# A projection's bias product rewritten in bfloat16, and an expert stage's row gathers issued at another place in GpSimd's program

## The chip, the cores and the metric

The kernel runs on one core of a Trainium2 chip. The metric is the device time of one execution in microseconds (us); lower is better. Engines are named as in the profile: PE (TensorE, matmul), PEld (its weight load), DVE (VectorE), ACT (ScalarE), POOL (GpSimd), SP (SyncE, which issues DMAs).

## The reference

The whole model embeds 16 images of 64 patches and 16 texts of 77 tokens (2256 rows of 256 numbers) and puts them through a scan block, a ternary FFN, an attention block and a mixture of experts, each with a layernorm ahead and a residual behind. The change touches the end of the attention block and the mixture of experts:

```
    # attention block, its end
    y = f @ Wo.T + bo
    mu = y.mean(axis=-1, keepdims=True)
    var = jnp.mean((y - mu) ** 2, axis=-1, keepdims=True)
    out = x + ln_w * (y - mu) * jax.lax.rsqrt(var + LN_EPS) + ln_b
...
    # mixture of 8 experts, 2 per row, with a capacity
    capacity = int(CAP_RATIO * N * K / E) + 1
    logits = xf @ router_w.T
    k_probs, k_idx = jax.lax.top_k(jax.nn.softmax(logits, axis=-1), K)
...
    buf = jnp.zeros((E, capacity, H)).at[flat_e, slot].add(dispatched)
    h = jax.nn.silu(jnp.einsum('ech,ehf->ecf', buf, w1))
    out_buf = jnp.einsum('ecf,efh->ech', h, w2)
    pair_out = out_buf[flat_e, slot] * keep[:, None]
    combined = jnp.sum(pair_out.reshape(N, K, H) * k_probs[..., None], axis=1)
    return combined.reshape(B, T, H) + x
```

## The kernel before

The program is a row of stages, one after the other; in each stage every engine has a program of its own, and semaphores join them. The order on an engine is the order in which the code is written. Two stages matter here.

**`finish`** (800 to 924 us). The 2256 rows are 18 tiles of 128 rows, in 6 chunks of 3 tiles. On PE, `project(u)` makes y of a chunk: for each tile two float32 products of 128 rows by 256 columns with Wo (L1497; each shows as two records in the trace) and one product that adds the bias bo (L1499): a row of ones, `one_row`, times the row bo, so that it contracts over one partition only, in float32. `logits(u)` then transposes the normalised rows (L1508) and multiplies by the router (L1515). PE's order is project(0), project(1), and then for u = 0 to 5: project(u + 2), while there is one, and logits(u). On DVE, `projected(u)` takes the statistics of y out of PSUM and centres it (L1591 to L1598), `normed(u)` adds the residual and takes the statistics of the next layernorm (L1606 to L1615), and `parameters(u)` (L1619, L1621) makes that layernorm's scale and shift; POOL makes the inverse roots between them (L1570), and ACT then writes the normalised rows xs (L1548), for which logits(u) waits. DVE's order is projected(0), projected(1), and for each u normed(u), projected(u + 2), parameters(u). So ACT gets the parameters of chunk u only after DVE is through projected(u + 2). At the start of the stage DVE sets constants (L1581 to L1584), and PE waits for three of them (`init`). After the last logits come the routing tables, mainly on DVE.

**`experts`** (924 to 1262 us). An expert has 6 blocks of 120 rows. PE first makes 16 groups of the hidden layer, r = 0 to 15 (128 features by 360 rows, 6 products each, L1714): the first half of an expert, called its h stretch here. After groups 5, 7, 9 and 11 it also transposes a quarter of the next expert's rows (`turn`, L1795). Then it makes 6 tiles of the output, 24 products each (its y stretch). Every float32 operand is split in a high and a low part. ACT writes the activations of a group twice, in full (`hid`, L1848) and as the high part (`hidh`, L1849), and the low part, their difference (`hidden_low`, L1758), is made by POOL for even groups and by DVE for odd ones. `hid` is a ring of four, so ACT can write group r only when the low part of group r - 4 is made:

```
                    act.wait_ge(low_ready[r % 2], FM * e + r // 2 + 1)
                    act.wait_ge(h_ready, NH * e + r + 1)
```

ACT also rounds the next weights (`w2h`, L1853, behind group 2), and DVE makes their low parts (`w_low`: L1905 behind its group 3, L1916 during the y stretch). POOL, besides its eight low parts, scatters the six output tiles (an indirect DMA that adds into DRAM, L1952) and gathers the rows of the expert after the next (six indirect DMAs, L1925). In its program they stand in turns, gather t ahead of scatter t, in the loop over the output tiles:

```
                for t in range(CT):
                    if more(old):
                        gather(source[:, old[1], t:t + 1], old[1], t)
                    pool.wait_ge(out_ready, CT * e + t + 1 + 2)
```

`more` is true for the first six experts: there are no rows to gather behind the eighth. Ahead of its first gather POOL waits for the transposes and pair weights of the expert whose buffer is overwritten, and for a copy of the row numbers, `source`, which DVE makes (L1909) ahead of its output tiles.

Of the kernel before, what the change touches and what calls it, by code (L numbers as in the profile page):

```python
# [23 lines left out]
P = 128  # L24
# [1379 lines left out]
def finish(k, ps, fT):  # L1404
    nc = k.nc
    W = k.weights
    with stage(k) as c:
# [14 lines left out]
        triub, onesb = sb("triu_bf16", [P, P], BF16), sb("ones_bf16", [P, P], BF16)  # L1422
        one_row = sb("one_row", [1, P])
        meta = sb("meta", [P, NT, META])
# [9 lines left out]
        def const(n):  # L1434
# [5 lines left out]

        names = ("consts", "init", "proj", "y", "steps", "hsteps", "var", "rstd", "var2", "rstd2", "params", "xs",
                 "h_out", "turned", "xT", "logits", "dsteps", "diff", "exp", "both", "rank", "meta", "table",
                 "table_out", "picked", "null", "w1_in", "w1_high")
        (consts_in, init, proj, y_ready, steps, hsteps, var, rstd, var2, rstd2, params, xs_ready, h_out, turned,
         xT_ready, logits_ready, dsteps, diff_ready, exp_ready, both_ready, rank_ready, meta_ready, table_ready,
# [42 lines left out]
        def _(pe):  # L1488
            pe.wait_ge(init, 3)

            def project(u):
                if u >= 2:
                    pe.wait_ge(y_ready, TC * (u - 1))
                for j in range(TC):
                    t = TC * u + j
                    for q in range(DM):
                        nc.tensor.matmul(y_bank(u, j), fT[:, q, t * P:t * P + P], W["Wo"][:, q, :],  # L1497
                                         start=(q == 0 and j != 1), stop=False, skip_group_check=True)
                    nc.tensor.matmul(y_bank(u, j), one_row[:], k.row("bo")[0:1, :], start=False, stop=True,  # L1499
                                     skip_group_check=True).then_inc(proj, 1)  # L1500
# [20 lines left out]
            for u in range(NCH):  # L1521
                if u + 2 < NCH:
                    project(u + 2)
                logits(u)
            pe.wait_ge(both_ready, 1)
            before = ps[:, 7, 0:NT * E].rearrange("p (t e) -> p t e", e=E)
# [53 lines left out]
        def _(dve):  # L1580
            nc.vector.memset(one_row[:], 1.0).then_inc(init, 1)  # L1581
            nc.vector.memset(onesb[:], 1.0).then_inc(init, 1)
            nc.vector.tensor_copy(triub[:], k.triu[:]).then_inc(init, 1)
            nc.vector.memset(meta[:], 0.0).then_inc(meta_ready, 1)  # L1584
            s_y, s_h = Steps(dve, steps), Steps(dve, hsteps)

# [131 lines left out]
def experts(k, ps):  # L1718
    nc = k.nc
    with stage(k) as c:  # L1720
# [141 lines left out]
        def _(dve):  # L1862
# [27 lines left out]
            def step(new, old):  # L1890
                if not old:
# [4 lines left out]
                    return  # L1896
                e, n = 2 * old[0] + old[1], old[1]
                for r in range(NH):
                    if r % 2 == 1:
# [7 lines left out]
                dve.wait_ge(out_free, e + 1)  # L1907
                if more(old):
                    nc.vector.tensor_copy(source[:, n], k.pick[:, ds(CT * (e + 2), CT)]).then_inc(source_ready, 1)  # L1909
                for t in range(CT):  # L1910
# [12 lines left out]
        def _(pool):  # L1923
# [8 lines left out]
            def step(new, old):  # L1932
                if not old:
                    return
                e = 2 * old[0] + old[1]
                for r in range(0, NH, 2):
                    hidden_low(pool, nc.gpsimd, e, r)
                if more(old):
# [4 lines left out]
                    pool.wait_ge(source_ready, e + 1)  # L1943
                    k.passed(nc.gpsimd)
                pool.wait_ge(out_free, e + 1)
                k.passed(nc.gpsimd)
                for t in range(CT):
                    if more(old):
                        gather(source[:, old[1], t:t + 1], old[1], t)
                    pool.wait_ge(out_ready, CT * e + t + 1 + 2)  # L1950
# [170 lines left out]
```

## Time and profile before

| | us |
|---|---|
| median of 3 runs (1259.15 to 1264.81) | 1263.02 |
| the profiled execution, its own time | 1264.2 |
| its span in the trace | 1262.4 |
| `finish` | 800.2 to 924.1 |
| `experts` | 924.1 to 1262.4 |
| PE busy | 1037.3 |
| mean granted PE clock, as a share of full speed | 0.884 |

The profile's rows are of one execution. Times in the trace count from the start of the span; the execution's own time is 1.8 us longer than its span. A busy PE is counted at whatever clock it had: at the lower granted clock the same products fill twice the time.

### The profile page before, as it was taken

To read this page: it belongs to the slowest core of one execution; us is meant where nothing else is said; L and a number is where in the kernel's file an instruction comes from. 1 tells how busy PE (TensorE), PEld (TensorE's weight loads), DVE (VectorE), ACT (ScalarE), POOL (GpSimd) and SP (SyncE) were. 2 spreads that over 40 slices of the span, in tenths; PEclk is the share of its full clock that TensorE was granted. 3 is DMA by queue.
4 is the path that set the end of the run, shared out by engine and by line. 5 is a ranking of instruction groups with operands and counts; after the bars stand their busy time and mean duration, and the time that the engine had idled before them with its cause. 6 is when DMAs were issued, how large, how long until landed. Compare 5 with 4: busy or idle time off the path is not lost. (4 is left out here: it accounts for less than half of the span.)

```text
span 1262.4 us, 17951 instructions
## 1 busy us (share of the span) xinstructions
PE 1037.3 (82%) x5451; PEld 800.0 (63%) x5452; DVE 713.6 (57%) x1557; ACT 572.8 (45%) x888; POOL 496.5 (39%) x408
## 2 busy tenths in 40 slices
PE   6959958983677794999999999878439899999996
PEld 2537736662344563777777776545329888988886
DVE  1556874555797433777777777242544554455541
ACT  1337972223676233566566665021405543435441
POOL 7020004431000435456556563010045667666653
PEclk9959988996898896999999999655559999999998
DMA  9300000000000016334543550101231443333422
GB/s 323 133 0 1 0 1 1 0 1 0 1 0 0 26 48 114 44 59 53 75 69 52 66 75 1 38 32 44 77 114 50 103 110 71 82 96 99 106 25 24
DMA packets 49694, 69.79 MB, mean 55 GB/s; under 512 B 10236, under 2 KB 41878, under 8 KB 47222
## 3 DMA queue, kind: packets, MB, share of 16 engines
q1 hardware_dynamic: 39542, 55.03, 18.5%
q0 software_dynamic: 10112, 14.27, 6.8%
q8 instruction: 20, 0.33, 0.1%
q14 instruction: 20, 0.16, 0.0%
HBM read 56.26 MB, written 13.01 MB: 55 GB/s over the span
## 5 line engine op out<-in xcount | busy, mean ns | idle before, releaser
L1248 PE MATMUL ps<-s_exp_and_cauchy,s_value_blocks 128*128 128x282 f32 x576 | 160.9, 417 | 3.3 <-issue 3.3
L1848 ACT ACTIVATE s_hidden<-ps 128x360 f32<-128x360 f32 x128 | 60.4, 472 | 162.0 <-PE ps L1714 149.5
L1216 POOL TENSOR_TENSOR s_value_blocks<-s_values,s_head_sum 128x1024 f32<-128x1024 f32 x32 | 75.6, 2363 | 134.2 <-PE ps L1280 128.6
L1248 PEld LDWEIGHTS ps<-s_exp_and_cauchy,s_value_blocks 128*128 128x128 f32 x576 | 103.9, 193 | 26.2 <-issue 3.9
L1714 PE MATMUL ps<-s_w_high,s_hidden_low 128*120 128x256 f32 x384 | 107.7, 281 | 0.0
L1714 PE MATMUL ps<-s_w_low,s_hidden_high 128*120 128x256 f32 x384 | 107.5, 280 | 0.0
L1714 PE MATMUL ps<-s_w_high,s_hidden_high 128*120 128x256 f32 x384 | 107.4, 280 | 0.0
L1714 PE MATMUL ps<-s_xT_high,expert_w_high 128*128 128x360 f32 x256 | 92.3, 361 | 15.5 <-ACT s_hidden_high L1849 14.2
L1758 POOL TENSOR_TENSOR s_hidden_low<-s_hidden,s_hidden_high 128x360 fp32r<-128x360 f32 x64 | 74.0, 1214 | 64.1 <-ACT s_hidden_high L1849 63.4
L1758 DVE TENSOR_TENSOR s_hidden_low<-s_hidden,s_hidden_high 128x360 fp32r<-128x360 f32 x64 | 55.3, 864 | 71.1 <-ACT s_hidden_high L1849 71.0
L1236 PE MATMUL ps<-qT,s_key_blocks 128*128 (+1 forms) x576 | 83.7, 303 | 9.8 <-POOL s_key_blocks L1207 9.8
L1952 POOL DMA_INDIRECT out_dram<-s_out,s_out_row x48 | 78.7, 1639 | 31.1 <-DVE s_out L1912 17.4
L1236 PEld LDWEIGHTS ps<-qT,s_key_blocks 128*128 128x128 f32 x576 | 76.8, 203 | 21.8 <-issue 21.8
L1323 ACT ACTIVATE s_ln_cauchy<-s_abs,vecs_sb 128x1269 f32<-128x1269 f32 x32 | 43.4, 1356 | 94.2 <-DVE s_abs L1370 85.3
L1714 PE MATMUL ps<-s_xT_low,expert_w_high 128*128 128x360 f32 x256 | 85.6, 334 | 0.0
L1714 PE MATMUL ps<-s_xT_high,s_w_low 128*128 128x360 f32 x256 | 85.6, 334 | 0.0
L1205 POOL TENSOR_TENSOR s_key_blocks<-kT,s_head_sum 128x1024 f32<-128x1024 f32 x32 | 71.1, 2221 | 14.6 <-DMA s_head_sum<-in_head_sum_dram 14.6
L1912 DVE TENSOR_SCALAR s_out<-ps,s_pair_weight 120x256 f32<-120x256 f32 x48 | 23.2, 484 | 88.7 <-PE ps L1714 87.7
L1367 DVE TENSOR_REDUCE s_max<-ps 128x141 bf16<-128x1269 f32 x32 | 47.4, 1482 | 44.9 <-PE ps L1236 44.9
L1714 PEld LDWEIGHTS ps<-s_w_high,s_hidden_low 128*120 128x120 f32 x384 | 69.8, 182 | 0.0
L1714 PEld LDWEIGHTS ps<-s_w_high,s_hidden_high 128*120 128x120 f32 x384 | 69.7, 181 | 0.0
L1714 PEld LDWEIGHTS ps<-s_w_low,s_hidden_high 128*120 128x120 f32 x384 | 69.6, 181 | 0.0
(296 smaller groups left out, 2444.3 us busy)
## 6 DMA issues: line engine op xcount, KB each, us to landing
s_values<-values SPq DMA_DIRECT2D x128, 128.0 KB, 3.8
expert_w<-in_w_dram SPq DMA_DIRECT2D x8, 1024.0 KB, 5.0
s_w<-in_w_dram SPq DMA_DIRECT2D x8, 1024.0 KB, 4.9
patches<-in_patches_dram SPq DMA_DIRECT2D x2, 1536.0 KB, 12.9
values<-s_v SPq DMA_DIRECT2D x6, 384.0 KB, 2.5
token_rows<-s_x SPq DMA_DIRECT2D x6, 384.0 KB, 2.6
out_dram<-H SPq DMA_DIRECT2D x6, 384.0 KB
s_values<-values SPq DMA_DIRECT2D x128, 16.0 KB, 3.8
```

Source lines behind the costliest of these rows:

```text
L1205: nc.gpsimd.tensor_tensor(out[:, 0:nk], over_heads(kT[:, n, ds(L * b, nk * DH)]).to_broadcast([P, nk, HG, DH]), mask.to_broadcast([P, nk, ...
L1216: nc.gpsimd.tensor_tensor(vb[:, n, 0:NKC - 1, :], v8[:, slot, 0:NKC - 1, cols], same_head, ALU.mult).then_inc(vb_ready, 1)
L1236: last = nc.tensor.matmul(bank(n, j), kb[:, n, j, :], qT[:, n, ds(L * b, L)], start=(j % KB == 0), stop=False, skip_group_check=True)
L1248: nc.tensor.matmul(o_pw, vb[:, n, j, :], pw[:, n, j, :], start=(j == 0), stop=(j == NKC - 1), skip_group_check=True)
L1323: nc.scalar.activation(w[:], a[:, n], ACT.Square, bias=k.vec("beta", n)).then_inc(sq_ready, 1)
L1367: nc.vector.tensor_reduce(mx[:], src, AX.XY, ALU.max).then_inc(max_ready, 1)
L1714: last = nc.tensor.matmul(out, left[x], right[y], start=(first and r == 0), stop=(final and r == 2))
L1758: raw.tensor_tensor(hidl[:, f, cols], hid[:, r % RING, :], hidh[:, f, cols].bitcast(F32), ALU.subtract).then_inc(low_ready[r % 2], 1)
L1848: nc.scalar.activation(hid[:, r % RING, :], ps[:, 2 + r % 2, 0:HC], ACT.Silu)
L1912: nc.vector.tensor_scalar(out[:, t, :], ps[0:CR, 4 + t % 2, 0:D], weight[:, n, t:t + 1], None, ALU.mult).then_inc(out_ready, 1)
L1952: nc.gpsimd.indirect_dma_start(k.out, bass.IndirectOffsetOnAxis(ap=target[:, old[1], t:t + 1], axis=0), out[:, t, :], None, compute_op=ALU ...
```

## The change

It has two parts. In `finish`, DVE splits the bias row in three bfloat16 parts that add up to it exactly, and puts them into rows 0, 32 and 64 of a 128-row tile, `bo_rows`, of zeros. PE adds the bias with one bfloat16 product of a 128x128 tile of ones with `bo_rows`, instead of the float32 product over one partition. PE's first wait is now for these rows (four counts), and the constant `triub` is waited for later, ahead of its own use.

In `experts`, POOL's gathers leave the loop of the scatters: one stands behind each of the low parts of groups 0, 2, 4, 6, 8 and 10. POOL's waits for them move to the start of its step, and DVE's copy of the row numbers to the start of DVE's step.

```diff
@@ finish
-        one_row = sb("one_row", [1, P])
+        bo_left, bo_part = sb("bo_left", [P, 2, D]), sb("bo_part", [P, 3, D], BF16)
+        bo_rows = sb("bo_rows", [P, D], BF16)
...
-            pe.wait_ge(init, 3)
+            pe.wait_ge(init, 4)
...
-                    nc.tensor.matmul(y_bank(u, j), one_row[:], k.row("bo")[0:1, :], start=False, stop=True,
+                    nc.tensor.matmul(y_bank(u, j), onesb[:], bo_rows[:], start=False, stop=True,
                                      skip_group_check=True).then_inc(proj, 1)
...
+            pe.wait_ge(init, 5)
             pe.wait_ge(both_ready, 1)
...
-            nc.vector.memset(one_row[:], 1.0).then_inc(init, 1)
             nc.vector.memset(onesb[:], 1.0).then_inc(init, 1)
+            s_b, s_y, s_h = Steps(dve, bsteps), Steps(dve, steps), Steps(dve, hsteps)
+            s_b(nc.vector.memset(bo_rows[:], 0.0))
+
+            left = k.row("bo")
+            for n in range(3):
+                s_b(nc.vector.tensor_copy(bo_part[:, n, :], left))
+                s_b.wait()
+                if n < 2:
+                    s_b(nc.vector.tensor_tensor(bo_left[:, n, :], left, bo_part[:, n, :], ALU.subtract))
+                    s_b.wait()
+                    left = bo_left[:, n, :]
+                at = 32 * n
+                nc.vector.tensor_copy(bo_rows[at:at + 1, :], bo_part[at:at + 1, n, :]).then_inc(init, 1)
             nc.vector.tensor_copy(triub[:], k.triu[:]).then_inc(init, 1)
@@ experts, DVE
                 e, n = 2 * old[0] + old[1], old[1]
+                if more(old):
+
+                    nc.vector.tensor_copy(source[:, n], k.pick[:, ds(CT * (e + 2), CT)]).then_inc(source_ready, 1)
                 for r in range(NH):
...
-                if more(old):
-                    nc.vector.tensor_copy(source[:, n], k.pick[:, ds(CT * (e + 2), CT)]).then_inc(source_ready, 1)
@@ experts, POOL
-                for r in range(0, NH, 2):
-                    hidden_low(pool, nc.gpsimd, e, r)
                 if more(old):
                     pool.wait_ge(turned, 4 * e + 4)
...
+                for r in range(0, NH, 2):
+                    hidden_low(pool, nc.gpsimd, e, r)
+                    if more(old) and r // 2 < CT:
+                        gather(source[:, old[1], r // 2:r // 2 + 1], old[1], r // 2)
...
                 for t in range(CT):
-                    if more(old):
-                        gather(source[:, old[1], t:t + 1], old[1], t)
                     pool.wait_ge(out_ready, CT * e + t + 1 + 2)
```

DVE's program at the start of `finish`, before, up to the statistics of the first tile (`s_triu_bf` is `triub`, `s_ones_bf` is `onesb`, `s_stats` the statistics that projected(0) takes):

```order
L1581 MEMSET s_one_row 1x128
L1582 MEMSET s_ones_bf 128x128
L1583 CAST s_triu_bf<-triu_sb 128x128
L1584 MEMSET s_meta 128x72
L1591 BN_STATS s_stats<-ps 128x6 x3
```

And now (`s_bo_part` holds the bfloat16 parts, `s_bo_left` what a part leaves over, `rows_sb` the row bo):

```order
L1583 MEMSET s_ones_bf 128x128
L1585 MEMSET s_bo_rows 128x128
L1589 CAST s_bo_part<-rows_sb 128x256
L1592 TENSOR_TENSOR s_bo_left<-rows_sb,s_bo_part 128x256
L1596 COPY s_bo_rows<-s_bo_part 1x256
L1589 CAST s_bo_part<-s_bo_left 128x256
L1592 TENSOR_TENSOR s_bo_left<-s_bo_left,s_bo_part 128x256
...
L1597 CAST s_triu_bf<-triu_sb 128x128
L1598 MEMSET s_meta 128x72
L1604 BN_STATS s_stats<-ps 128x6 x3
```

PE's first product, which waited for the first three rows, now waits for the eight rows from L1589 to the third L1596 (the last three repeat and are left out), and the cast of `triub` has moved behind them.

POOL's program in an expert's step, before, from the end of its low parts into the output loop (`s_rows` are the gathered rows, `out_dram` the scattered output, ISA and REGISTER_ALU rows are waits):

```order
L1758 TENSOR_TENSOR s_hidden_low<-s_hidden,s_hidden_high 128x360
L1939 ISA
L1941 REGISTER_ALU
L1925 DMA s_rows<-token_rows,s_source_row 120x260
L1950 ISA
L1952 DMA out_dram<-s_out,s_out_row 3024x256
L1925 DMA s_rows<-token_rows,s_source_row 120x260
L1950 REGISTER_ALU
L1952 DMA out_dram<-s_out,s_out_row 3024x256
```

And now, from the start of the step, and behind the dots its output loop:

```order
L1953 REGISTER_ALU
L1770 ISA
L1771 TENSOR_TENSOR s_hidden_low<-s_hidden,s_hidden_high 128x360
L1939 DMA s_rows<-token_rows,s_source_row 120x260
L1770 REGISTER_ALU
...
L1964 ISA
L1966 DMA out_dram<-s_out,s_out_row 3024x256
L1964 REGISTER_ALU
L1966 DMA out_dram<-s_out,s_out_row 3024x256
```

The gathers moved from the loop of the scatters, which is now scatters alone, to behind six of the eight low parts.

## Rows read from the trace of the kernel before

**Rows 1.** The page, part 2: the granted clock in 40 slices.

```profile
PEclk9959988996898896999999999655559999999998
```

**Rows 2.** Timeline of `finish`, one chunk: start, duration, engine, operation [idle before].

```profile
837.17 2.06 PE L1497 MATMUL ps<-Wo_sb,fT 128*128 128x256 f32 x4
839.15 1.22 PE L1499 MATMUL ps<-rows_sb,s_one_row 1*128 1x256 f32 x2
840.30 2.08 PE L1497 MATMUL ps<-Wo_sb,fT 128*128 128x256 f32 x4
...
846.72 0.43 DVE L1591 BATCH_NORM_STATS2 s_stats<-ps 128x6 f32<-128x256 f32 x1 [2.39 <-PE ps L1499]
...
849.05 1.58 ACT L1548 ACTIVATE s_x<-H,s_minus_mean_rstd,s_h_rstd 128x256 f32<-128x256 f32 x3 [14.52 <-DVE s_one_plus_rstd L1621]
```

**Rows 3.** Timeline, the start of `finish` and ACT's first work there.

```profile
800.59 1.13 PE L1497 MATMUL ps<-Wo_sb,fT 128*128 128x256 f32 x4 [3.25 <-DVE s_triu_bf L1583]
...
830.44 1.58 ACT L1548 ACTIVATE s_x<-H,s_minus_mean_rstd,s_h_rstd 128x256 f32<-128x256 f32 x3 [32.13 <-DVE s_one_plus_rstd L1621]
```

**Rows 4.** Stretches: length, busy us (records) of PE, PEld, DVE, ACT, POOL, clock, DMA.

```profile
40.00:65.00 25.00, 25.00 (x91) 14.61 (x92) 19.54 (x48) 7.21 (x5) 0.00 (x0) 1.00 0.15 55
189.14:194.13 4.99, 4.99 (x12) 3.87 (x12) 0.76 (x2) 0.00 (x0) 1.35 (x2) 0.50 0.01 3
194.13:197.55 3.42, 0.32 (x2) 0.00 (x0) 1.99 (x8) 2.95 (x3) 0.72 (x1) 1.00 0.00 0
200.54:204.38 3.84, 3.84 (x10) 3.04 (x10) 1.44 (x3) 0.00 (x0) 3.61 (x6) 0.50 0.00 0
204.38:210.00 5.62, 5.62 (x20) 3.42 (x18) 4.14 (x13) 1.75 (x3) 2.48 (x4) 1.00 0.00 0
...
801.80:828.00 26.20, 26.20 (x50) 13.70 (x50) 9.20 (x32) 0.00 (x0) 2.56 (x3) 0.50 0.11 40
```

**Rows 5.** Timeline of the ternary FFN: bfloat16 products of this size at clock 0.50.

```profile
405.01 1.89 PE L879 MATMUL ps<-w_down_ternary,s_gqT 128*128 128x256 bf16 x8 [1.12 <-ACT s_gqT L909]
```

**Rows 6.** The cast at L275: its duration in ns (min/median/max), shape.

```profile
L275 DVE CAST ident_bf<-ident_sb x1: 228/228/228, 23.1 to 23.1; 128x128 bf16<-128x128 f32 x1
```

**Rows 7.** A chunk of `finish`, columns as in rows 4.

```profile
849.05:867.72 18.67, 13.60 (x36) 8.72 (x36) 5.74 (x23) 4.04 (x8) 1.70 (x2) 0.50 0.12 42
```

**Rows 8.** Three h stretches, instructions on the transposed rows alone: length, PE, PEld, DVE.

```profile
982.23:1003.96 21.73, 17.59 (x64) 11.40 (x64) 4.23 (x8) 1.00 0.47 129
1020.90:1042.93 22.03, 18.77 (x64) 12.39 (x64) 4.23 (x8) 0.92 0.50 127
...
1214.89:1234.06 19.17, 17.79 (x64) 11.46 (x64) 0.00 (x0) 1.00 0.12 13
```

**Rows 9.** Timeline of POOL, then ACT, then DVE, where the third expert begins.

```profile
1025.34 1.02 POOL L1925 DMA_INDIRECT s_rows<-token_rows,s_source_row  x1 [0.30 <-issue]
1026.67 1.62 POOL L1952 DMA_INDIRECT out_dram<-s_out,s_out_row  x1 [0.30 <-issue]
1027.74 3.64 POOL L1758 TENSOR_TENSOR s_hidden_low<-s_hidden,s_hidden_high 128x360 fp32r<-128x360 f32 x3
...
1029.39 0.47 ACT L1848 ACTIVATE s_hidden<-ps 128x360 f32<-128x360 f32 x1 [1.75 <-POOL s_hidden_low L1758]
...
1023.96 0.53 DVE L1758 TENSOR_TENSOR s_hidden_low<-s_hidden,s_hidden_high 128x360 fp32r<-128x360 f32 x1 [1.82 <-ACT s_hidden_high L1849]
```

**Rows 10.** Timeline of POOL in the h stretch of the last expert.

```profile
1217.48 1.55 POOL L1758 TENSOR_TENSOR s_hidden_low<-s_hidden,s_hidden_high 128x360 fp32r<-128x360 f32 x1
...
1229.52 0.96 POOL L1758 TENSOR_TENSOR s_hidden_low<-s_hidden,s_hidden_high 128x360 fp32r<-128x360 f32 x1 [1.27 <-ACT s_hidden_high L1849]
```

**Rows 11.** Timeline of DVE and POOL in a y stretch.

```profile
1049.18 2.28 DVE L1916 TENSOR_TENSOR s_w_low<-expert_w,expert_w_high 128x2048 fp32r<-128x2048 f32 x1
1049.30 3.06 POOL L1925 DMA_INDIRECT s_rows<-token_rows,s_source_row  x1 [0.30 <-issue]
```

More of the change, by code:

```diff
@@ L1439, in finish @@
         partition, tile_no, valid, trash_row = const(1), const(NT), const(1), const(BLOCKS)[0:CR]
-        names = ("consts", "init", "proj", "y", "steps", "hsteps", "var", "rstd", "var2", "rstd2", "params", "xs",
+        names = ("consts", "init", "proj", "y", "bsteps", "steps", "hsteps", "var", "rstd", "var2", "rstd2", "params", "xs",
                  "h_out", "turned", "xT", "logits", "dsteps", "diff", "exp", "both", "rank", "meta", "table",
                  "table_out", "picked", "null", "w1_in", "w1_high")
-        (consts_in, init, proj, y_ready, steps, hsteps, var, rstd, var2, rstd2, params, xs_ready, h_out, turned,
+        (consts_in, init, proj, y_ready, bsteps, steps, hsteps, var, rstd, var2, rstd2, params, xs_ready, h_out, turned,
          xT_ready, logits_ready, dsteps, diff_ready, exp_ready, both_ready, rank_ready, meta_ready, table_ready,
@@ L1580, in _ @@
         def _(dve):
-            nc.vector.memset(one_row[:], 1.0).then_inc(init, 1)
             nc.vector.memset(onesb[:], 1.0).then_inc(init, 1)
+            s_b, s_y, s_h = Steps(dve, bsteps), Steps(dve, steps), Steps(dve, hsteps)
[10 more added lines that the diff above has]
+                nc.vector.tensor_copy(bo_rows[at:at + 1, :], bo_part[at:at + 1, n, :]).then_inc(init, 1)
             nc.vector.tensor_copy(triub[:], k.triu[:]).then_inc(init, 1)
             nc.vector.memset(meta[:], 0.0).then_inc(meta_ready, 1)
-            s_y, s_h = Steps(dve, steps), Steps(dve, hsteps)
             def projected(u):
```

## The prediction

> **What bounds the kernel now.** I read the page's row of the granted clock first: it is full or near it but for a run of fives, the slices of `finish` [rows 1]. What PE does there, it does at half speed. The timeline of a chunk shows what it is spent on: the four float32 records of a tile take 2.06 us, the next tile's begin 3.13 after them (837.17 to 840.30), so the two records of the one-row bias product cost 1.15 of 3.15, though they contract over a single partition [rows 2]. The last statistics wait for that product, and ACT starts 2.33 us behind them (846.72 to 849.05): bias product, DVE, ACT, then logits is the chain of a chunk. At the stage's start PE waits for DVE's constants, begins at 800.59, and makes nine tiles in a row before ACT's first work at 830.44 [rows 3].
>
> In `experts` I compared the h stretches. Those behind an expert that gathered last 21.73 to 22.03 us (six, mean 21.83), and the last one, behind an expert that gathered nothing, 19.17, though PE is busy as long in it [rows 8]. The timeline says why: POOL is still at gather 1.02 and scatter 1.62, with 0.30 before each, when the new expert has begun; its first low part starts at 1027.74, and ACT waits for it until 1029.39, idle 1.75, PE behind it [rows 9]. A gather and a scatter take 3.24 together, more than PE's output tile (the y stretch from 1003.96 to 1020.90, 16.94, by six is 2.82) [rows 8], so POOL ends each y stretch late.
>
> **The bias product.** 18 times two float32 records leave, and 18 bfloat16 records come. At the lower clock eight bfloat16 products of this size took 1.89, 0.24 each [rows 5]. I take 0.25; the upper bound is a float32 record of the same size, 0.50 (a quarter of 2.00), the lower bound nothing. A tile at the lower clock then takes 2.00 + 0.25 = 2.25 instead of 3.15, three tiles 6.75 instead of 9.45.
>
> The price is DVE's: eight more instructions ahead of PE's first product. A cast of half this size took 0.228 [rows 6], statistics of this size 0.43 [rows 2]; at 0.25 on average this is 2.0 us (0.9 to 3.4 by half the one and the whole of the other). PE would begin at 802.6. What waits behind: all nine tiles, and nothing else that is not waiting for them anyway. The later cast of `triub` is needed only for the ranks, behind the last logits, so it costs nothing.
>
> **The clock.** This is the open term. With the one-row products in between, PE was busy for 26.2 us on end from 801.80, and the clock stayed at 0.50 (1.2 GHz). Elsewhere the same float32 shape, all 128 rows, and no one-row products: busy for 4.99 and for 3.84 us at 0.50, and then 1.00 [rows 4]. Against this stands the first stage, where a mix of the same two kinds kept 1.00 for 25 us: it did not lose a clock that it had. The Trainium skill ("TensorE: Matmul & The Clock Gate", Part 1) says that the clock is raised by how busy the array has been; a stretch that is busy throughout at 0.50 does not bear that out for records alone, and by the rule taken so the new product would change nothing in the clock, which is rival B. I take the dense rows as nearest: the new product fills all 128 rows too, so PE, from 802.6, gets the full clock about 6 us on (1 us more than the longer of the two, as PE comes out of an idle stretch). Three tiles at 2.25 then end near 808.9 (a little faster at the end), and six at half of that with its gaps, 1.15, near 815.9.
>
> Then DVE sets the end of the start. y(0) is ready 2.33 after project(0), at 811.2; project(1) ends at 812.4, y(1) is ready at 814.7; behind it come normed(0), projected(2) and parameters(0), which are one chunk of DVE's work, 5.74 busy [rows 7], with some 0.4 of waits for POOL 6.1: ACT begins near 820.9 instead of 830.44, **-9.5**. If the clock stays low, nine tiles end at 802.6 + 20.3 = 822.9 and ACT begins at 825.2, -5.2.
>
> Three chunks still hold a project in the loop (u = 0, 1, 2; period 18.67). At the lower clock each gains 2.7. PE idles some 4 us in such a chunk, waiting for ACT, so I let the clock fall to 0.50 there, and rise inside the 6.75 us of project, 4.99 in as above; the 1.76 left take half, 5.9 in all: -3.5 each, **-10.6** in all (-8.1 without a rise). The last chunks and the tables hold no bias product: nothing. `finish` together: **-20.1**, or -13.3 without the clock. With 0.50 for the new product and no clock it is -8.8, the lowest.
>
> **The gathers.** POOL's output loop is now scatters alone, 1.62 + 0.30 against PE's 2.82, so POOL is at its first low part in time, as in the last expert, where it began 2.59 us after the h stretch (1217.48 against 1214.89) [rows 8, 10]. In the h stretch POOL has a low part 0.96 [rows 10], 0.30 and a gather 1.02 [rows 9] for each pair of groups, 2.28; PE takes 19.17 / 8 = 2.40 for a pair in the last expert, ACT's rounding of the weights (w2h) included, and a little more with a transpose in it. POOL thus just keeps up. It may also lag: PE's last group needs ACT's group 13 (a bank of two), and the even low part that ACT needs before it is that of group 8. This one is ready at 2.59 + 0.96 + 4 x 2.28 = 12.7 after the start of the stretch, and what comes behind it, two activations of 0.47 on ACT [rows 9] and a pair of groups on PE, needs 0.9 + 2.40, so it could be 3.2 us late before 19.17 is passed. One collision is sure: DVE's w_low stands behind its group 3, in the same stretch; in the y stretch a gather beside such an instruction of 2.28 took 3.06 instead of 1.02 [rows 11]; +2.0 once, which the 3.2 covers. The Trainium skill ("SBUF — State Buffer", Who interferes with whom) has DVE and GpSimd share a pair of ports that one holds for a whole instruction, so that the other waits; the row agrees, 1.02 becoming 3.06. By that rule DVE's odd low parts, 0.53 each [rows 9], would also take turns with the gathers, some +0.5 for each of four pairs, which with the 2.0 passes the 3.2 by 0.8, 5 us in six experts.
>
> So the six experts that gather should need about 19.17, plus four transposes of the next expert that the last one lacks (0.6 together), plus a rest for collisions: 19.9 to 20.1. I take 20.1, -1.7 in each of six stretches, **-10.2**. Bounds: 0 and -2.1. The copy of `source` and POOL's waits, now at the start of the step, follow what DVE has just done (pair weights, at the end of its last step): their cover is the 2.59 us before the first low part. The gathered rows are needed an expert later: nothing.
>
> **Sum.** 1264.2 - 20.1 - 10.2 = 1233.9 on the profiled execution; the median lies 1.2 below that one, so **1233**.
>
> **The rivals.**
> B: the clock does not rise. For it: 26.2 us busy at 0.50; against it the two dense stretches. -13.3 - 10.2: 1239.
>
> C: the gathers are slowed by DVE among the low parts and give back what they gain. The h stretch returns to 21.83 when the low part of group 8 is late by that much: 2.59 + 0.96 + 4 x (1.26 + g) + 2.0 + 0.9 + 2.40 = 21.83, g = 2.0 us for a gather, between the rows' 1.02 and 3.06. -20.1 alone, or a little worse: 1243 to 1245.
>
> D, the other side: every gather in an h stretch takes the 3.06 of rows 11. By the same sum the stretch is 26.1, +4.3 in six, and PE's longer waits cost clock as they do where a stretch shows 0.92 with 1.2 more busy us [rows 8]: +5.5 x 6 = +33, less 20.1 is +13: 1276. It turns the whole into a loss from g = 2.5 on. Against it: DVE has one instruction of 2.28 in the stretch, its others are 0.53.
>
> E: the clock, once up, stays up through the loop, and a chunk with a project costs nearer 11 than 15: 12 us more off, 1221. Against it: PE idles over 4 us in each chunk.
>
> **How the numbers follow.** The likeliest case has 0.57, by itself 1228 to 1240 (prep 0.9 to 3.4, gathers 0 to -2.1 in part); B 0.17, C 0.15, E 0.06, D 0.05. Range 1223 to 1247: it leaves out D, most of E and the ends of C. A measurement of this kernel tells about 0.5%, 6.3 us, from no change. Faster by more than that are all but D and a mixture of B and C with a costly product: 0.91; within it 0.04; slower 0.05.
>
> **What would show it.** The changed kernel's trace: PE's first product at about 802.6; the gap between a tile's float32 groups from 1.15 to 0.25 (half clock); granted clock 1.00 in 809 to 816 (right) or 0.50 (B); ACT's first work in `finish` near 821; chunks with a project near 15.2; h stretches of the six gathering experts near 20, and ACT no longer idle behind POOL's low part at a stretch's start. Wrong would make it: gathers of over 2 us in h stretches, or DVE's low parts growing from 0.53 to over 1.5 beside them.

## The result, and the profile after

The changed kernel takes 1225.02 us (median of 4 runs, 1224.15 to 1225.85) against 1262.74 before: a ratio of 0.9702, 95% interval 0.9684 to 0.9721, so 37.7 us less. 1233 was forecast, with 1223 to 1247 around it. Both parts did what they were forecast to do, and each gave more. Of the four runs of `e2` below, one was slow (1340.46 us at a mean granted clock of 0.778) and its ratio leaves that one out. All stage times below are from single profiled executions; the stage `finish` starts between 797.6 and 800.7 us in them, though nothing ahead of it differs, so its parts are compared from its own start (DVE's first constant).

| from the traces, us | before | after | forecast of the difference |
|---|---|---|---|
| span | 1262.4 | 1224.1 | -30.3 |
| start of `finish` to ACT's first work there | 30.29 | 19.47 | -9.5 |
| the three chunks with a project in the loop | 55.94 | 43.72 | -10.6 |
| h stretch of the first expert, with its own transposes ahead of it | 26.17 | 25.72 | 0 |
| h stretches of experts two to seven, together | 130.98 | 115.55 | -10.2 |
| h stretch of the last expert | 19.17 | 19.19 | 0 |

(Before: 800.15 to 830.44, and on to 886.38; after: 800.71 to 820.18, and on to 863.90. From there to the first expert's h stretch it is 52.74 and 52.73.) The parts sum to -38.9, and the 0.56 by which the stage begins later in the second trace makes -38.3, the difference of the spans.

The page of the changed kernel, the row of the granted clock in 40 slices, which answers to [rows 1]:

```profile
PEclk9969997997699698899999999876558999999998
```

Of the run of a 6 and four fives an 8, a 7, a 6 and two fives are left. The timeline at the start of `finish`, columns as in [rows 3]:

```profile
803.41 2.07 PE L1498 MATMUL ps<-Wo_sb,fT 128*128 128x256 f32 x4 [5.53 <-DVE s_bo_rows L1596]
805.27 0.42 PE L1500 MATMUL ps<-s_bo_rows,s_ones_bf 128*128 128x256 bf16 x1
805.49 1.91 PE L1498 MATMUL ps<-Wo_sb,fT 128*128 128x256 f32 x4
...
810.13 1.03 PE L1498 MATMUL ps<-Wo_sb,fT 128*128 128x256 f32 x4
811.00 0.27 PE L1500 MATMUL ps<-s_bo_rows,s_ones_bf 128*128 128x256 bf16 x1
811.10 1.03 PE L1498 MATMUL ps<-Wo_sb,fT 128*128 128x256 f32 x4
...
820.18 1.58 ACT L1550 ACTIVATE s_x<-H,s_minus_mean_rstd,s_h_rstd 128x256 f32<-128x256 f32 x3 [21.32 <-DVE s_one_plus_rstd L1634]
```

PE starts 2.70 after the stage, behind DVE's copy of the third part of the bias. The first tile takes 2.08 (803.41 to 805.49) and the later ones 0.97 (810.13 to 811.10), since the clock rises in between. The same in stretches (columns as in [rows 4]):

```profile
803.41:808.48 5.07, 5.07 (x13) 3.80 (x14) 1.05 (x4) 0.00 (x0) 0.00 (x0) 0.50 0.40 167
808.50:815.16 6.66, 6.66 (x33) 4.93 (x32) 5.57 (x21) 0.00 (x0) 1.71 (x2) 0.97 0.00 0
821.81:832.99 11.18, 10.21 (x33) 7.77 (x33) 1.87 (x8) 2.44 (x5) 0.85 (x1) 0.51 0.21 72
```

It was at 0.50 for the 5.07 us of the first row and for some 0.4 of the second (0.97 over 6.66), so about 5.5 us after PE's start it was full, where before it stayed at 0.50 for 26.2 [rows 4]. In the first chunk of the loop (third row) it is low again nearly all through. `e1`, `e7` and `e8` below have the same `finish`: ACT's first work there comes 19.45 to 19.49 after the stage's start, and the three chunks take 43.71 to 43.75, so the clock rises at the same places each time. That chunk's timeline, answering to [rows 2]:

```profile
826.89 2.05 PE L1498 MATMUL ps<-Wo_sb,fT 128*128 128x256 f32 x4
828.74 0.42 PE L1500 MATMUL ps<-s_bo_rows,s_ones_bf 128*128 128x256 bf16 x1
828.95 1.91 PE L1498 MATMUL ps<-Wo_sb,fT 128*128 128x256 f32 x4
...
830.87 1.91 PE L1498 MATMUL ps<-Wo_sb,fT 128*128 128x256 f32 x4
```

At the lower clock a tile takes 1.92 (828.95 to 830.87) where it took 3.15 [rows 2]. The three chunks take 15.19, 14.47 and 14.06, so from one to the next the clock rises earlier inside them.

The h stretches of the second, the third and the last expert, columns as in [rows 8]:

```profile
959.30:978.53 19.23, 17.58 (x64) 11.40 (x64) 4.21 (x8) 1.00 0.57 157
995.48:1014.69 19.21, 17.58 (x64) 11.40 (x64) 4.21 (x8) 1.00 0.55 155
1176.53:1195.72 19.19, 17.82 (x64) 11.45 (x64) 0.00 (x0) 1.00 0.12 14
```

Experts two to six need now what the last one needs, though they gather and transpose and it does neither. (The seventh, which transposes and does not gather, takes 19.44.) The timeline inside the third expert's stretch, POOL, then DVE, then ACT:

```profile
1002.10 1.01 POOL L1939 DMA_INDIRECT s_rows<-token_rows,s_source_row  x1 [0.18 <-issue]
1003.12 2.69 POOL L1771 TENSOR_TENSOR s_hidden_low<-s_hidden,s_hidden_high 128x360 fp32r<-128x360 f32 x1
...
1009.34 0.98 POOL L1771 TENSOR_TENSOR s_hidden_low<-s_hidden,s_hidden_high 128x360 fp32r<-128x360 f32 x1
...
1002.70 2.28 DVE L1921 TENSOR_TENSOR s_w_low<-s_w,s_w_high 128x2048 fp32r<-128x2048 f32 x1
...
1009.39 1.33 DVE L1771 TENSOR_TENSOR s_hidden_low<-s_hidden,s_hidden_high 128x360 fp32r<-128x360 f32 x1
...
1011.73 0.47 ACT L1861 ACTIVATE s_hidden<-ps 128x360 f32<-128x360 f32 x1 [0.47 <-PE ps L1727]
```

DVE's w_low does not stretch the gather that was under way at 1002.10, but the low part behind it, to 2.69. The low part of group 8 is ready at 1010.32, and ACT, which needs it at 1011.73, waits for PE, no longer for POOL as in [rows 9]. All instructions of these two lines in the changed kernel (ns, min/median/max):

```profile
L1939 POOL DMA_INDIRECT s_rows<-token_rows,s_source_row x36: 980/1074/1125, 926.1 to 1121.2; - x36
...
L1771 DVE TENSOR_TENSOR s_hidden_low<-s_hidden,s_hidden_high x64: 524/1304/1483, 926.4 to 1196.8; 128x360 fp32r<-128x360 f32 x64
```

No gather comes near 3.06 [rows 11]; it is DVE's low part that pays, 1.30 in the median where it took 0.53 [rows 9]. The long ones begin beside a low part of POOL's (1009.39 beside 1009.34), not beside a gather.

### The profile page after: what moved, and what is told of

It is laid out like the page before. It is cut to its first block and busy times, and to the rows that moved or that the text cites. A ratio compares the mean times of both kernels' runs of the same rounds, so it can differ in the third digit from the quotient of the medians.

```text
span 1224.1 us, 17924 instructions
## 1 busy us (share of the span) xinstructions
PE 1003.5 (82%) x5433; PEld 787.1 (64%) x5434; DVE 720.9 (59%) x1565; ACT 572.8 (47%) x888; POOL 500.7 (41%) x408
## 5 line engine op out<-in xcount | busy, mean ns | idle before, releaser
L1966 POOL DMA_INDIRECT out_dram<-s_out,s_out_row x48 | 85.2, 1775 | 65.3 <-DVE s_out L1926 56.9
L1771 DVE TENSOR_TENSOR s_hidden_low<-s_hidden,s_hidden_high 128x360 fp32r<-128x360 f32 x64 | 66.6, 1041 | 48.4 <-ACT s_hidden_high L1862 48.4
L1771 POOL TENSOR_TENSOR s_hidden_low<-s_hidden,s_hidden_high 128x360 fp32r<-128x360 f32 x64 | 82.3, 1287 | 22.2 <-ACT s_hidden_high L1862 21.3
L1205 POOL TENSOR_TENSOR s_key_blocks<-kT,s_head_sum 128x1024 f32<-128x1024 f32 x32 | 71.1, 2222 | 14.7 <-DMA s_head_sum<-in_head_sum_dram 14.7
```

The costliest lines, as they stand in the source:

```text
L1205: nc.gpsimd.tensor_tensor(out[:, 0:nk], over_heads(kT[:, n, ds(L * b, nk * DH)]).to_broadcast([P, nk, HG, DH]), mask.to_broadcast([P, nk, ...
L1771: raw.tensor_tensor(hidl[:, f, cols], hid[:, r % RING, :], hidh[:, f, cols].bitcast(F32), ALU.subtract).then_inc(low_ready[r % 2], 1)
L1966: nc.gpsimd.indirect_dma_start(k.out, bass.IndirectOffsetOnAxis(ap=target[:, old[1], t:t + 1], axis=0), out[:, t, :], None, compute_op=ALU ...
```

## The experiments

Theory 1 on the bias: the old product cost its own two records and gaps around them, and by filling one row of the array it also kept the clock down. Its rival: the clock went by something else about the product (its type, its length, the gaps). Theory on the gathers: what counts is that they leave the loop of the scatters, where POOL is short of time. Its rivals: their place among the low parts matters, or the gain comes from the copy of the row numbers, which DVE now makes earlier (no run tests this last one).

**The parts alone.** `e1` has the new `finish` and the old `experts`, `e2` the reverse.

> Only the bias part (the whole of the new finish, the experts as before). In the changed kernel finish is 22.5 us shorter, counted to the first expert's h stretch, and the h stretches 15.9 shorter together. If the parts are independent, this gives about 1240 (1262.7 less 22.5), with h stretches still at 21.7 to 22.0. If they help each other through the clock or DMA, it differs by over 3 us.

> Only the gathers part (the experts as changed, finish as before). If the parts are independent: 1262.7 less 15.9, about 1247, with h stretches of 19.2 in the six experts that gather, and finish as before with the granted clock at 0.50. If the gathers' gain needs the other part: nearer 1255.

e1: 1239.3 (ratio 0.9819, 0.9802 to 0.9835), 23.1 less. e2: 1246.6 to 1248.9 (ratio 0.9889, 0.9869 to 0.9909), which is 14.0 of 1262.3. Together 37.1, against 37.7 for both: within the intervals, of some 2 us each, they are independent. The h stretches of e1 (second and third expert), and then those of e2 with the start of its `finish`:

```profile
957.17:978.91 21.74, 17.62 (x64) 11.40 (x64) 4.23 (x8) 1.00 0.48 129
995.86:1017.67 21.81, 18.63 (x64) 12.33 (x64) 4.23 (x8) 0.92 0.49 129
```

```profile
979.80:999.04 19.24, 17.60 (x64) 11.41 (x64) 4.21 (x8) 1.00 0.56 157
1015.99:1035.20 19.21, 17.58 (x64) 11.41 (x64) 4.21 (x8) 1.00 0.54 156
...
799.70:826.00 26.30, 26.30 (x51) 13.83 (x50) 9.20 (x32) 0.00 (x0) 2.56 (x3) 0.50 0.10 39
```

The h stretches follow the gathers alone, the clock of `finish` the bias alone.

**What the clock goes by.** Three forms of the product in the changed kernel. `e3`: float32 over all 128 rows.

```diff
-        bo_left, bo_part = sb("bo_left", [P, 2, D]), sb("bo_part", [P, 3, D], BF16)
-        bo_rows = sb("bo_rows", [P, D], BF16)
+        ones, bo_rows = sb("ones", [P, P]), sb("bo_rows", [P, D])
...
-                    nc.tensor.matmul(y_bank(u, j), onesb[:], bo_rows[:], start=False, stop=True,
+                    nc.tensor.matmul(y_bank(u, j), ones[:], bo_rows[:], start=False, stop=True,
...
```

> The changed kernel, but the bias is one float32 product over all 128 partitions (ones times a tile with bo in row 0 and zeros), still two records. It tells what the clock goes by. Theory 1: the one-row products kept the clock down, by leaving the array almost empty; so here it rises as in the changed kernel, and only the records cost more, 0.85 instead of 0.21 at half clock: first chunk's ACT at about 821, a loop's chunk about 1 to 2 us longer than in the changed kernel, in all about 1229. Theory 2: the fewer or bfloat16 records made the clock rise; then it stays at 0.50 here through the first nine tiles, ACT begins near 826, and the kernel takes about 1237.

`e4`: bfloat16 over one row.

```diff
-                    nc.tensor.matmul(y_bank(u, j), onesb[:], bo_rows[:], start=False, stop=True,
+                    nc.tensor.matmul(y_bank(u, j), onesb[0:1, :], bo_rows[0:1, :], start=False, stop=True,
```

> The changed kernel, but the bfloat16 bias product contracts over row 0 alone, so the two lower parts of the bias are left out. Theory 1 (one-row products keep the clock down): the clock stays at 0.50 for at least longer than 5 us in the first nine tiles, and the time is 1230 or more. Theory 2 (what matters is that the product is bfloat16 and short, the array busy): the same as the changed kernel, 1225.

`e10`: three such products over one row.

```diff
-                    nc.tensor.matmul(y_bank(u, j), onesb[:], bo_rows[:], start=False, stop=True,
-                                     skip_group_check=True).then_inc(proj, 1)
+                    for n in range(3):
+                        last = nc.tensor.matmul(y_bank(u, j), onesb[0:1, :], bo_part[0:1, n, :], start=False,
+                                                stop=(n == 2), skip_group_check=True)
+                    last.then_inc(proj, 1)
```

> The changed kernel with the bias exact as three bfloat16 products over one partition (the three parts, from the tile of the parts). One-row bfloat16 alone let the clock rise after 9 us instead of 5. Theory 1 (an array with one row filled counts little, so the share of time of one-row products decides): they are now about a quarter of a tile's time, nearer to the kernel before (27%) than to one product (9%), and the clock rises later still or never: 1236 or more. Theory 3 (the gaps around a one-row product decide, 0.4 us in each tile whether one product or three): the share of gaps is lower than with one product, the clock rises after 9 us or sooner, 1233.

e3 1226.3 (0.9712, 0.9696 to 0.9728), e4 1231.0 (0.9752, 0.9736 to 0.9769), e10 1243.6 (0.9842, 0.9826 to 0.9858). Stretches of the nine tiles in e3, e4 and e10, in this order:

```profile
801.40:805.30 3.90, 3.90 (x10) 3.18 (x11) 0.11 (x2) 0.00 (x0) 0.00 (x0) 0.57 0.87 290
805.30:815.00 9.70, 9.70 (x45) 8.18 (x43) 7.35 (x25) 0.00 (x0) 1.71 (x2) 1.00 0.01 5
```

```profile
800.73:809.70 8.97, 8.97 (x19) 4.99 (x19) 2.86 (x12) 0.00 (x0) 0.82 (x1) 0.50 0.23 95
809.70:816.38 6.68, 6.68 (x27) 3.94 (x26) 4.70 (x16) 0.00 (x0) 0.89 (x2) 0.99 0.00 0
```

```profile
801.50:826.30 24.80, 24.80 (x63) 13.02 (x63) 9.49 (x34) 0.00 (x0) 2.56 (x3) 0.50 0.08 34
```

Timeline rows of e4, and then of e10, give what a one-row product costs:

```profile
800.73 2.07 PE L1498 MATMUL ps<-Wo_sb,fT 128*128 128x256 f32 x4 [5.53 <-DVE s_bo_rows L1596]
802.74 0.39 PE L1500 MATMUL ps<-s_bo_rows,s_ones_bf 1*128 1x256 bf16 x1
803.06 2.08 PE L1498 MATMUL ps<-Wo_sb,fT 128*128 128x256 f32 x4
```

```profile
801.50 2.08 PE L1498 MATMUL ps<-Wo_sb,fT 128*128 128x256 f32 x4 [5.53 <-DVE s_bo_rows L1598]
...
804.26 2.08 PE L1498 MATMUL ps<-Wo_sb,fT 128*128 128x256 f32 x4
```

A tile is 2.33 long in e4 (800.73 to 803.06) and 2.76 in e10. Full rows in float32 (e3, with a shorter preparation, so that PE starts 0.95 behind the stage): PE starts at the full clock, keeps it for about 0.5 us (0.57 over 3.90) and has it back 3.4 us later. In the kernel before PE also started at the full clock (four records in 1.13 [rows 3]), lost it, and did not get it back. So it is not the type and not the number of records; nor is it what the rows hold, as 127 of e3's 128 rows of the bias are zeros. One row in bfloat16 (e4): after 9.0. Three of them (e10): not within 24.8 us, though PE is busy all of it and the type is that of the changed kernel. e10 also decides between one-row time and gaps. The four float32 records take 1.70 at this clock (in the changed kernel a tile's 1.92 less the 0.22 from 805.27 to 805.49 that its product takes), and one more one-row record 0.21 (two more make 0.43 between e4 and e10). So the one-row products take 0.21 of a tile in e4 and 0.64 in e10, and the rest, the gaps, 0.42 in both. The clock rose where the gaps were the larger share of a tile, and the theory of the gaps, whose forecast for e10 was 1233, falls. Theory 1 stands. One-row time together with its gaps grows from e4 to e10 as well (0.63 to 1.06), and the runs do not part the two.

**What the new product and its preparation cost.** `e5` leaves out the bias product, and with it bo in y; DVE's preparation stays.

```diff
-                    nc.tensor.matmul(y_bank(u, j), onesb[:], bo_rows[:], start=False, stop=True,
-                                     skip_group_check=True).then_inc(proj, 1)
...
+                    last.then_inc(proj, 1)
```

> The changed kernel without any bias product (bo is left out of y), DVE's preparation kept. It prices the new product. From the timeline a tile takes 1.92 at half clock instead of 1.71 without the product, 0.97 instead of 0.87 at full: with the clock rising as in the changed kernel, 3 chunks of 0.3 to 0.6 are left to gain, about 1.5 us, so about 1223.5. If the product costs more than its place in the timeline shows (by the 0.50 of a float32 record), 1218 to 1220.

1220.2 (0.9656, 0.9640 to 0.9672), 4.8 less than the changed kernel (3.5 between the two spans). All nine tiles in one row of the timeline:

```profile
803.13 10.77 PE L1498 MATMUL ps<-Wo_sb,fT 128*128 128x256 f32 x36 [5.53 <-DVE s_bo_rows L1596]
```

The start is 0.63 shorter (18.84 to ACT's first work), as three records of 0.22 are. The three loop chunks take 40.73 instead of 43.72, which is 3.0 where three records each are 0.6 at most, 1.9 in all. The rest, 1.1, goes with the clock, which is back at full earlier in them (first chunk 13.50 instead of 15.19); that is an inference, as no run holds the clock apart from the records there.

`e6` moves PE's wait for the rows behind the first tile's two products.

```diff
-            pe.wait_ge(init, 4)
...
+                    if t == 0:
+                        pe.wait_ge(init, 4)
                     nc.tensor.matmul(y_bank(u, j), onesb[:], bo_rows[:], start=False, stop=True,
```

> The changed kernel, but PE waits for the bias rows only ahead of its first bias product, so the two products of the first tile run before. It prices DVE's preparation. In the changed kernel PE begins at 803.4, 2.7 us behind the stage's start. If the preparation is on the path, PE begins about 2 us earlier, the first bias product at 803.4 or so, the first tile's 1.7 us are saved and the clock, counting from an earlier start, rises earlier: ACT's first work 1.7 to 2.2 us earlier, 1223. If DVE, being busy with the preparation, would have been the bound anyway: no change, 1225.

1221.2 (0.9668, 0.9652 to 0.9684), 3.8 less than the changed kernel.

```profile
798.70 1.10 PE L1496 MATMUL ps<-Wo_sb,fT 128*128 128x256 f32 x4 [2.77 <-PEq L160]
801.46 0.39 PE L1500 MATMUL ps<-s_bo_rows,s_ones_bf 128*128 128x256 bf16 x1 [1.66 <-DVE s_bo_rows L1596]
```

```profile
801.46:806.90 5.44, 5.44 (x15) 4.08 (x16) 2.14 (x10) 0.00 (x0) 0.10 (x1) 0.50 0.42 167
```

The first tile's products run under DVE's preparation, and ACT begins 18.48 after the stage's start (798.75) instead of 19.47, where 1.7 to 2.2 were expected. The clock rose no earlier: its low stretch ends 8.15 behind the stage's start, as in the changed kernel (8.2). So what is saved is a tile at the full clock, 0.97, and not one at the low clock with an earlier rise on top. The loop chunks take 41.46, 2.3 less, though nothing in them differs; the clock comes back earlier in them (in the first 10.2 us into the chunk instead of 12.7). The preparation was on the path, for 1.0.

**Where the gathers stand.** `e7` puts an expert's six gathers in a clump behind its last low part.

```diff
                 for r in range(0, NH, 2):
                     hidden_low(pool, nc.gpsimd, e, r)
-                    if more(old) and r // 2 < CT:
-                        gather(source[:, old[1], r // 2:r // 2 + 1], old[1], r // 2)
+                if more(old):
+                    for t in range(CT):
+                        gather(source[:, old[1], t:t + 1], old[1], t)
```

> The changed kernel, but an expert's six gathers stand in one clump behind the last low part, ahead of the scatters. It asks whether the place among the low parts matters, or only that they leave the loop of the scatters. A clump is 6 x 1.3 = 7.8 us; the first scatter, which had 2.8 us of y stretch ahead of it, comes 5 to 6 late, and a scatter takes 1.9 against PE's 2.8, so the loop has caught up by 0.9 x 6 = 5.4 at its end. Theory 1 (POOL's sum over h and y stretch is what matters): POOL is late by under 1 us at the next expert, the h stretches stay at 19.2 to 19.5, 1225 to 1227. Theory 2 (the scatters must be in step with PE): the next low part is late by 2 or more, h stretches of 20.5 to 21.5, 1233 or more.

1222.9 (0.9686, 0.9670 to 0.9702), a little under the 1225 to 1227 of theory 1 and with an interval that overlaps the changed kernel's, h stretches 19.2. The third expert's, and POOL's timeline in the y stretch behind it:

```profile
993.25:1012.45 19.20, 17.55 (x64) 11.41 (x64) 4.23 (x8) 1.00 0.54 135
```

```profile
1013.73 1.29 POOL L1939 DMA_INDIRECT s_rows<-token_rows,s_source_row  x1 [0.17 <-issue]
...
1023.42 1.63 POOL L1967 DMA_INDIRECT out_dram<-s_out,s_out_row  x1 [0.30 <-issue]
...
1032.97 1.60 POOL L1967 DMA_INDIRECT out_dram<-s_out,s_out_row  x1 [0.30 <-issue]
1033.99 2.45 POOL L1771 TENSOR_TENSOR s_hidden_low<-s_hidden,s_hidden_high 128x360 fp32r<-128x360 f32 x2
```

The y stretch begins at 1012.45, and the first scatter stands at 1023.42, behind the clump; the scatters then go at 1.9 each, and POOL is back at its low parts 4.6 into the next h stretch (1029.40), 2 later than in the last expert [rows 10]. There is no loss, since the first low part is needed by ACT's group 4 only, which comes behind its rounding of the weights (6.6 into the stretch in the changed kernel, 1002.08 less 995.48). So POOL is late by the 2 of theory 2, not by under 1, and the time and the h stretches are still those of theory 1. POOL has the same low parts, gathers and scatters in an expert in the kernel before, the changed one and this one; what differs is when it reaches its low parts: 6.8 into the stretch before (1027.74 less 1020.90 [rows 8, 9]), which costs, and 4.6 here, which does not.

Two things were in POOL's way in the loop before, the turns of gathers and scatters and a wait for the copy of the row numbers:

```profile
1045.65 1.02 POOL L1925 DMA_INDIRECT s_rows<-token_rows,s_source_row  x1 [1.64 <-DVE s_source_row L1909]
```

This first gather begins 2.72 into its y stretch (1042.93), where that of e7 begins 1.28 into its own. No run moves the copy alone, so how much of the gain is the copy's and how much is that of leaving the loop is not shown.

`e8` issues every gather of the h stretches twice, the second into a buffer that nobody reads.

```diff
                         gather(source[:, old[1], r // 2:r // 2 + 1], old[1], r // 2)
+                        nc.gpsimd.indirect_dma_start(
+                            again[:, r // 2, :], None, k.rows_dram,
+                            bass.IndirectOffsetOnAxis(ap=source[:, old[1], r // 2:r // 2 + 1], axis=0)).then_inc(again_in, 16)
...
```

> The changed kernel with every gather in the h stretches issued twice (the second into a buffer that nobody reads). It tells whether POOL is at its limit there. If POOL keeps up with nothing to spare, the stretch follows the sum of the prediction with 1.24 more in each pair: 2.59 + 0.96 + 4 x 3.5 + 0.9 + 2.4, 20.9 instead of 19.2, +1.7 in six, 1235. If POOL has more slack than that (DVE's low parts take the waits, and the stretch is bound by ACT's rounding): under 1228. If a wait of DVE on POOL's gathers grows too: over 1240.

1241.7 (0.9823, 0.9807 to 0.9839), beyond the first two forecasts and in the range of the third, though not for its reason: DVE's low parts take 0.53 in the median here, less than in the changed kernel. The h stretch of the second expert, and POOL and ACT in it:

```profile
961.17:983.37 22.20, 17.68 (x64) 11.38 (x64) 4.22 (x8) 1.00 0.57 156
```

```profile
979.33 0.97 POOL L1772 TENSOR_TENSOR s_hidden_low<-s_hidden,s_hidden_high 128x360 fp32r<-128x360 f32 x1
...
980.41 0.47 ACT L1862 ACTIVATE s_hidden<-ps 128x360 f32<-128x360 f32 x1 [1.86 <-POOL s_hidden_low L1772]
```

+3.0 in each of five stretches, +2.4 in the first expert's. The low part of group 8 is ready 19.1 into the stretch (980.30), 4.3 later than the 14.8 of the changed kernel (1010.32 less 995.48), and there ACT had 1.4 to spare (1011.73 less 1010.32): 4.3 - 1.4 is 2.9. So POOL's slack in the changed kernel is about 1.4 us for an expert, a gather and a bit. The 20.9 of the first forecast had left out what w_low costs POOL once, here 0.9 (one second gather of 1.88, at 970.48), and had the first low part 0.6 too short (1.57, at 963.73, for 0.96); with both it is 22.4.

**What holds the h stretch now.** `e9` is e6 with ACT's rounding of the second weights in eight pieces, and DVE's low part of these behind its group 11; `e11` is e9 with the clump of e7.

```diff
-                        nc.scalar.activation(w2h[:], w2[:], ACT.Copy).then_inc(w2_high, 1)
+                    if 2 <= r < 10:
+                        part = nc.scalar.activation(w2h[:, r - 2], w2[:, r - 2], ACT.Copy)
+                        if r == 9:
+                            part.then_inc(w2_high, 1)
...
-                    if r == 3:
+                    if r == 11:
                         dve.wait_ge(w2_high, e + 1)
```

> The kernel that waits at the first bias product, and in the experts ACT's rounding of the second weights (1.92 us in one piece behind group 2) in eight pieces behind groups 2 to 9; DVE's low part of these weights moves behind its group 11. It asks what holds the h stretch at 19.2. If it is ACT's one piece (PE waits 1.6 for it in each h stretch): stretches of 17.7 to 18.2, 8 to 12 us in eight experts, 1209 to 1213. If POOL with its gathers holds it (its even low part of group 8 came 0.1 us before ACT used it): little is gained in the six that gather, 2 to 3 us in the last two, 1218.

> The one before with the gathers in a clump behind the last low part, as two runs above. If POOL's gathers hold the h stretch once the rounding is in pieces, this is faster than that one by up to 1 us for each expert, 1204 to 1210; if the clump makes the scatters late, slower by that.

e9: 1227.7 (0.9721, 0.9705 to 0.9738), slower than e6. e11: 1218.4 (0.9655, 0.9638 to 0.9672), the fastest that was run, less than either kernel and less than e6 by an amount (2.8) that the two intervals do not quite tell from none. The h stretches of a gathering and of the last expert in e9 with its chain of waits in the former, and the same stretches in e11:

```profile
955.57:975.62 20.05, 17.50 (x64) 11.40 (x64) 4.21 (x8) 1.00 0.40 104
1180.63:1198.33 17.70, 17.61 (x64) 11.48 (x64) 0.00 (x0) 1.00 0.13 15
```

```profile
by line: PE ps L1727 21.3%; issue 19.9%; DVE s_hidden_low L1771 19.4%; DVE s_w_low L1924 14.8%; ACT s_hidden_high L1862 9.0%; DVE s_xT_high L1901 9.0%; ACT s_w_high L1867 3.6%; DVE s_xT_low L1903 1.0%; DVEq L1902 0.8%; ACT s_hidden L1861 0.
...
```

```profile
952.95:971.88 18.93, 17.51 (x64) 11.41 (x64) 4.24 (x8) 1.00 0.32 76
1169.28:1186.99 17.71, 17.62 (x64) 11.49 (x64) 0.00 (x0) 1.00 0.12 15
```

In the last expert 19.19 becomes 17.70, so the rounding in one piece, or w_low, which moved as well, was the bound; no run parts these two. In an expert that gathers, DVE takes its place in e9, by its low parts that wait for POOL, the transposed rows and w_low, all now late in the stretch; so neither of the two forecasts held there. Two of e9's y stretches, the second and the sixth expert's, also take 18.6 where the others take 17.0; PE had waited 2.2 for w_low ahead of the second's, and its mean granted clock in both is 0.91. Why these two and not the others is open. Without the gathers among the low parts (e11) the stretch is 18.93, and all y stretches are 17.0 to 17.1; e11 is 9.3 below e9, of which these two are 3.1.

## Why the prediction was right, and where its sizes were off

The measured 1225.0 lies in the range, but below the 1228 to 1240 that the likeliest case was given: both parts went the way forecast, and both sizes were too small.

**The bias, records.** The mechanism held, the size was too small. A tile at the lower clock was put at 2.25 and took 1.92; the step that was off is the split of the old tile in 2.00 for the float32 records and 1.15 for the product. The four records alone take 1.70, so the one-row product cost 1.45: the gap ahead of it had been counted with the records. The new one costs 0.22, where 0.25 was taken. At 1.92 and a low clock throughout, nine tiles are 17.3, and with 2.70 ahead and 2.33 behind ACT would have begun 22.3 after the stage's start, 8.0 earlier than before; and a loop chunk would have gained 3.7, 11 in three. So of some 23.0 about 19 are records, where 13.3 were forecast, and 4 the clock, where 6.8 were. This split is an estimate; no run has the new product at the low clock throughout.

**The clock.** It rose 5.5 us after PE's start, where 6 was said, and rival B is out. The reason given, that with full rows in place of the one-row products the clock comes up, is borne out by e3, e4 and e10 for the start of the stage. The Trainium skill ("TensorE: Matmul & The Clock Gate", Part 1) lets the clock go by how busy the engine has been; e10, with PE busy for 24.8 us at 0.50, shows that records on the engine are not enough for that. In the loop the rise was taken as equal in three chunks, 5.9 a project; they took 15.19, 14.47 and 14.06, so rival E, a clock that stays up, is out as well. That the first met the 15.2 of the forecast is luck: its project ran at the low clock to the end (0.51 through 821.81 to 832.99), and the smaller tile made up for the missing rise. So full rows alone do not settle the clock there.

**The preparation.** 2.70 from the stage's start to PE's first product, where 2.45 was forecast (802.6 less 800.15). It is on the path as said; e6 takes part of it back.

**The gathers.** -15.4 in six stretches where -10.2 was forecast, beyond the bound of -2.1 each. The mis-sized term is what was set aside for four transposes (0.6) and for collisions (0.3): with them a stretch is 19.23, without either 19.19. They cost nothing that shows in the stretch of the experts that gather; what holds it at 19.2 is ACT's rounding in one piece, as far as e9's last expert shows, where w_low moved too. POOL's own sum held: the low part of group 8 was put at 12.7 and 2.0 for w_low, 14.7, and came at 14.8; the slack left was 1.2 by the sum and 1.4 by the trace. That it agrees to 0.1 is in part luck: the first low part took 1.57 for 0.96, the waits ahead of the gathers 0.18 for 0.30, and w_low cost 1.7 for 2.0, on the low part behind the gather (2.69) and not on the gather. That DVE and POOL take turns came as "SBUF — State Buffer" (Who interferes with whom) of the Trainium skill has it, but DVE's low parts did the waiting (0.53 to 1.30), beside POOL's low parts and not its gathers, where the prediction had put 0.5 for each pair on POOL; it cost nothing there. The prediction gave the whole gain to the loop of scatters; the earlier copy of the row numbers, which it counted as a cost to be covered, may have a part in it (e7). Rivals C and D needed gathers of 2.0 and 2.5 (2.6 by D's own costs, 5.5 for 4.3 of stretch in six experts); the longest took 1.125.

What stays open is why the clock's rise moves from chunk to chunk, and with it 1 to 2 us of e5's and e6's gain, and what the copy of the row numbers is worth alone.

## What to carry to other kernels

Here a product over one partition cost its full columns (0.21 in bfloat16), gaps of 0.42, and, as one float32 or three bfloat16 products in each tile, the clock of everything around it; the same sum as one bfloat16 product over all rows, with exact parts in spare rows, cost a seventh of the float32 one (0.22 against 1.45, at the low clock). Work on a queue that is late at the end of a phase can move to where the queue waits: find from when on somebody needs the queue's next result, and sum what it has to do until then. Here the exact place mattered little (e7) as long as that sum fitted (e8). Price a record by the pitch of the pattern with and without it, not by its row in a timeline.

## What was not expected of the hardware

A one-row bfloat16 product of 256 columns stretched a tile by 0.63 (2.33 against 1.70) and a full one by 0.22, so filling 128 rows, 125 of them with zeros, was cheaper than filling one. An indirect gather beside a DVE instruction with two SBUF inputs kept its 1.0 us when it had begun first (1002.10, DVE from 1002.70), and took 3.06 when it began second [rows 11].
